# Channel attention with two sequences in turns on the halves of TensorE, and 28 identity transposes in the tail

**Profile.** The page is one execution under the profiler, slowest core; times in us unless marked ns, Lnnn a source line. Parts: engine busy times, 40 slices in busy tenths (PEclk is TensorE's granted clock), DMA queues, the critical chain, the costliest instruction groups (busy, mean ns, idle before and its releaser), DMA issues.

```text
span 416.2 us, 10398 instructions; the slowest of 8 cores (413.3 to 416.2 us)
## 1 busy us (share of the span) xinstructions
PE 376.2 (90%) x4242; PEld 324.0 (78%) x4242; DVE 257.4 (62%) x529; ACT 229.3 (55%) x432; POOL 137.0 (33%) x185
## 2 busy tenths in 40 slices
PE   5877869868999999989999999999899999989697
PEld 4765756747898767678988989888679898788597
DVE  6869697797847555646534466338476456764742
ACT  3685843745676455647364464644475455744652
POOL 2493332741140400517541342435273411210300
PEclk9889998998999999999999999999999999999999
DMA  7637140211114300434412404322231011111001
GB/s 205 237 98 211 49 145 9 41 64 52 53 52 130 114 10 0 106 98 126 131 38 92 128 2 128 101 79 78 77 103 54 2 52 52 53 53 52 2 2 50
DMA packets 9999, 32.51 MB, mean 78 GB/s; under 512 B 1440, under 2 KB 3168, under 8 KB 9952
## 3 DMA queue, kind: packets, MB, share of 16 engines
q1 hardware_dynamic: 9952, 31.85, 25.8%
HBM read 30.27 MB, written 0.52 MB: 74 GB/s over the span
## 4 chain that ended last, share of the span: by engine, by line
PE 65%; DVE 15%; issue 7%; ACT 6%; POOL 3%; DMA 2%; SPq 0%; POOLq 0%; ACTq 0%; DVEq 0%
PE bank L495 33%; PE bank L908 8%; PE bank L741 6%; PE bank L861 4%; PE bank L888 3%; DVE inv_heads L1446 2%; PE bank L796 2%; PE bank L815 2%; DMA columns<-in_columns 2%; PE bank L874 1%; DVE x_norm L1373 1%; POOL rstd L1743 1%; POOL probs L1788 1%; ACT chain_hi L1017 1%; DVE probs L1435 1%
## 5 line engine op out<-in xcount | busy, mean ns | idle before, releaser
L1810 POOL TENSOR_TENSOR probs_wide<-exp_wide,inv_sum 128x256 f32<-128x256 f32 x32 | 20.6, 646 | 93.3 <-DVE inv_sum L1619 93.3
L1766 POOL TENSOR_TENSOR kv_lo<-kv_raw,kv_hi 128x256 fp32r<-128x256 f32 x44 | 36.5, 861 | 28.7 <-ACT kv_hi L1023 28.7
L1330 DVE TENSOR_TENSOR chain_lo<-chain_raw,chain_hi 128x1024 fp32r<-128x1024 f32 x28 | 36.8, 1316 | 13.8 <-ACT chain_hi L1017 13.7
L495 PE MATMUL bank<-xT_hi,chain_hi 128*128 128x256 f32 (+1 forms) x148 | 39.7, 350 | 4.3 <-ACT q_wide L1222 2.5
L495 PE MATMUL bank<-xT_lo,chain_hi 128*128 128x256 f32 (+1 forms) x148 | 37.1, 333 | 1.1 <-DVE xT_lo L1387 1.1
L495 PE MATMUL bank<-xT_hi,chain_lo 128*128 128x256 f32 (+1 forms) x148 | 36.6, 329 | 0.0
L1607 DVE TENSOR_REDUCE row_max<-bank 128x4 f32<-128x260 f32 x32 | 13.2, 414 | 37.5 <-PE bank L861 37.5
L1222 ACT ACTIVATE q_wide<-bank,columns 128x512 f32<-128x512 f32 x32 | 22.0, 687 | 25.6 <-PE bank L495 24.2
L1743 POOL TENSOR_TENSOR rstd<-rstd,minus_half 128x2 f32<-128x2 f32 x14 | 10.2, 729 | 76.4 <-DVE rstd L1366 76.4
L1017 ACT ACTIVATE chain_hi<-chain_raw 128x1024 fp32r<-128x1024 f32 x28 | 29.4, 1050 | 6.6 <-DMA chain_raw<-in_chain 6.2
L495 PE MATMUL bank<-kv_hi,cT_hi 128*128 128x256 f32 x128 | 27.3, 295 | 5.1 <-DVE early_store L1344 1.9
(11 more groups left out here) (190 smaller groups left out, 1016.3 us busy)
## 6 DMA issues: line engine op xcount, KB each, us to landing
chain_raw<-in_chain SPq DMA_DIRECT2D x28, 512.0 KB, 4.8
kv_raw<-in_kv SPq DMA_DIRECT2D x11, 768.0 KB, 5.1
contexts<-in_kv SPq DMA_DIRECT2D x5, 768.0 KB, 5.5
v_there<-v_here SPq DMA_DIRECT2D x8, 128.0 KB, 3.1
rows<-in_rows SPq DMA_DIRECT2D x1, 640.0 KB, 6.5
contexts<-in_ctx SPq DMA_DIRECT2D x2, 256.0 KB, 3.4
x_norm<-in_xT SPq DMA_DIRECT2D x1, 512.0 KB, 8.8
early_store<-in_ctxT SPq DMA_DIRECT2D x1, 512.0 KB, 10.8
```

What stands on the lines that cost most here:

```text
L495: mm = pe.matmul(to, stationary(left, k), moving(right, k), start=(n == 0 and k == 0), stop=(n == len(parts) - 1 and k == depth - 1))
L1330: nc.vector.tensor_tensor(chain_lo[:, at, :], chain_raw[:, b % CHAIN_RAW, :], chain_hi[:, at, :].bitcast(F32), ALU.subtract).then_inc(chai ...
L1766: last = nc.gpsimd.tensor_tensor(kv_lo[:, at, part], raw_of(u)[:, part], kv_hi[:, at, part].bitcast(F32), ALU.subtract)
L1810: nc.gpsimd.tensor_tensor(probs_wide[:, h % 2, :, :], exp_wide[:, h % 2, :, 0:SEQ], inv, ALU.mult).then_inc(w_normed, 1)
```

**Starting point.**

| | before |
|---|---|
| median of 3 runs | 419.04 us (418.2 to 419.09) |
| profiled execution, its own time | 418.03 us |
| span of its slowest core (core 4) | 416.2 us |
| spans of all cores | 413.3 to 416.2 us |
| PE busy | 376.2 us (90% of the span) |
| DVE, ACT, POOL busy | 257.4, 229.3, 137.0 us |
| mean granted TensorE clock by core | 0.975 to 0.988 |
| channel stage on core 4 | about 134 to 171 us |

**Reference program.**

```python
x = _L0_xattn_ref(x, ctx, ...)   # attention over 16 heads of 16, gated residual
x = _L1_xattn_ref(x, ctx, ...)   # attention, then an MLP (256 -> 1024 -> 256), tanh gelu
x = _L2_xattn_ref(x, ctx, ...)   # attention over channels: see below
x = _L3_xattn_ref(x, ctx, ...)   # two wide attentions (16 heads of 128), then an MLP

def _L2_xattn_ref(x_c, x_s, Wn, bn, Wm, bm, Wl, bl, Wo, bo):   # per sequence: (64, 256)
    Mn = _conv1x1(Wn, bn, _inorm(x_c))
    Mm = _conv1x1(Wm, bm, _inorm(x_s))
    A = softmax(einsum('bct,bcs->bts', Mn, Mm), axis=-1)       # 256 x 256 a sequence
    Ml = _conv1x1(Wl, bl, x_s)
    Mo = einsum('bcs,bts->bct', Ml, A)
    return _conv1x1(Wo, bo, Mo) + x_c
```

**Modification.** The scores of the two sequences of a tile are issued together, their matmuls alternating between the two halves of TensorE's rows, into two PSUM banks; the attention products of a tile likewise alternate between the two halves of its columns. The slots at which scores and attention products stand are moved accordingly, and the waits now ask for both sequences of a tile. In the tail, 16 transposes of the identity stand ahead of the transposes of the normalised first half, and 12 behind them.

```diff
-            def channel_score(b):
-                u, t, s = b // 4, b // 2 % 2, HALVES[b % 2]
+            def channel_scores(pair):
+
+                u, t = pair // 2, pair % 2
                 pe.wait_ge(front_read[u], front_use(u, "query") + 1)
-                wait_count(pe, c_exped, b - 1)
-                if b == 0:
+                wait_count(pe, c_exped, 2 * pair)
+                if pair == 0:
                     pe.wait_ge(activated, 2 * STEPS)
                 for k in range(CT):
-                    mm = pe.matmul(score_banks[b % 2][:, k * D:(k + 1) * D], channel_query[s, u, t, k * P:(k + 1) * P],
-                                   channel_key[s, u, t, :], start=True, stop=True)
-                mm.then_inc(c_scored, 1)
+                    for bank, s in zip(score_banks, HALVES):
+                        mm = pe.matmul(bank[:, k * D:(k + 1) * D], channel_query[s, u, t, k * P:(k + 1) * P],
+                                       channel_key[s, u, t, :], start=True, stop=True)
+                        if k == CT - 1:
+                            mm.then_inc(c_scored, 1)
...
-            def channel_attend(b):
-                u, t, s = b // 4, b // 2, HALVES[b % 2]
-                pe.wait_ge(c_turned_read, b + 1)
+            def channel_attend(t):
+
+                pe.wait_ge(c_turned_read, 2 * (t + 1))
                 pe.wait_ge(mlp_added, min(t, 1) + 1)
                 wait_count(pe, c_added, t - 1)
                 for k in range(CT):
-                    mm = pe.matmul(channel_out_banks[t % 2][s, 0:D], channel_value[:, u, t % 2, k, s],
-                                   channel_probsT[:, b % 2, k, :], start=(k == 0), stop=(k == CT - 1))
-                mm.then_inc(c_attended, 1)
+                    for half, s in enumerate(HALVES):
+                        mm = pe.matmul(channel_out_banks[t % 2][s, 0:D], channel_value[:, t // 2, t % 2, k, s],
+                                       channel_probsT[:, half, k, :], start=(k == 0), stop=(k == CT - 1))
+                        if k == CT - 1:
+                            mm.then_inc(c_attended, 1)
 
             def channel():
                 for slot in range(UNITS + 3):
-                    if slot < UNITS:
-                        channel_score(slot)
+                    if slot == 0:
+                        channel_scores(0)
                     if slot == 0:
                         mlp_step(0, 2 * STEPS + 1)
                     elif slot == 3:
                         channel_query_of(1)
                     fill("channel", slot)
+                    if slot in (2, 4, 6):
+                        channel_scores(slot // 2)
+                    if slot in (4, 6, 8, 10):
+                        channel_attend(slot // 2 - 2)
                     if 2 <= slot < UNITS + 2:
                         channel_turn(slot - 2)
-                    if slot >= 3:
-                        channel_attend(slot - 3)
                     if slot == 9:
                         turn_normal("x3", 0, x_norm)
...
                 if i == 1:
+                    keep_busy(16)
                     turn_normal("x5", 0, x_norm)
+                    keep_busy(12)
+
+            def keep_busy(count):
+
+                pe.wait_ge(w_turned_read, 2 * HEAD_PAIRS)
+                for _ in range(count):
+                    pe.transpose(turn_bank[:, 0:P], ident[:, :], ident[:, :])
```

**Effect.** Faster: a run takes 0.54% less time than it did.

| | before | after |
|---|---|---|
| median | 419.04 us (5 runs, 418.2 to 419.18) | 416.62 us (5 runs, 415.28 to 416.86) |
| after to before | | 0.9946, 95% interval 0.9933 to 0.9959 |
| profiled execution, its span | 418.03 us, 416.2 us | 416.86 us, 415.1 us |
| PE busy on the page | 376.2 us | 371.8 us |

A forecast was written before the change was run, and what follows sets the result against it. TensorE was taken to bound the channel stage: 419.0 - 8.3 (overlap) + 3.0 (new waits, imperfect overlap) + 0.4 (tail) = 414.1 us, stated as 414.2 us, range 411.2 to 418.0 us.

The forecast's parts named there:

- The overlap: Channel stage: a pair of sequences costs little more than one, saving at most 8.3 us on scores and attention products.
- The new waits: Channel stage: scores wait for both exponents, last two attention products for a transpose's copy; with imperfect overlap 3 us.
- Passing on: Wide stage, bound by TensorE too: it should pass on the 5.3 us left of the channel stage's saving.
- The 16 and 12 transposes: Tail: sixteen take 1.8 us in a 0.83 us gap, delaying x5's transposes about 0.9 us; twelve cost nothing.
- The clock: Tail: 1.7 us can come back on cores where the granted clock fell; core 4, the slowest, only pays.
- the tail's total: Tail: net effect of the added transposes and the returning clock, +0.4 us.

**Why the direction was right and the size half of the forecast.**

The main cause of the measured outcome: scores and attention products of two sequences now overlap and free 8.2 us of TensorE in the channel stage, and 5.3 us of that turned into new waits of TensorE inside the same stage, which shrank from 36.1 to 33.55 us on every core. The tail's transposes then took back 0.45 to 0.7 us. The measured median went from 419.04 to 416.62 us, where 414.2 was forecast.

- **The overlap: right.** The forecast was that a pair costs little more than one sequence, at most 8.3 us less. A pair took 1.06 and 1.02 us where one sequence took 1.06 and 1.01 us, 8.2 us less over the stage. With one full-array transpose between the two sequences of a pair the overlap vanished, and the stage took 41.25 us. The Trainium skill, "TensorEngine Tiling (Array Packing)", section "Key Properties", states that different tiles of the array can load weights and multiply in parallel; the 1.06 us for 8 records agrees. It was not the alternation that did it: with the sequences of a pair one after the other the stage took the same 33.5 us, and two of a pair's 8 records started within its first 0.14 us, where one did when a sequence stood alone. The Trainium skill, "TensorE: Matmul & The Clock Gate", section "Part 3: Packing small matmuls — row/col tiling", has matmuls start and end strictly in program order. The two early starts, and all 8 records in 1.07 us although the program has all four of one half first, do not fit that, and the measurement decides.
- **The new waits: right in kind, mis-sized, and partly the wrong ones. This is the step that failed.** The forecast put them, with what the overlap would lack, at 3 us: scores waiting for both exponents of the pair before, and late attention products waiting for transposes to be copied out. The first did not happen (TensorE's idle time ahead of scores is 0.0 us). The second did, at about 1.8 us with the transposes of x3. What was overlooked is what the removed products had been covering. Pieces of keys and values share one PSUM bank and now stand back to back, or wait for a copy that VectorE's fixed order puts late: 2.8 us of waits, from 0.8 us. And the second query product waited 1.56 us for a norm that VectorE's fixed order put behind a maximum. Together they measured 5.3 us of new waits, and 0.35 us more in the records around them. With a second bank for four of the pieces the stage fell to 30.9 to 31.3 us and the kernel to 0.9903 of before (0.9872 to 0.9934); with the norm ahead of the maximum the stage fell to 32.85 us. Both show that the waits, not the overlap, held the missing gain.
- **Passing on: right.** From the channel stage to the tail both kernels take 215.0 to 215.2 us.
- **The 16 and 12 transposes: right in what they cost.** The 16 were to delay x5's transposes by 0.9 us and the 12 to cost nothing. x5's transposes came 0.76 us later, and the products behind them started 2.41 us after them, where it had been 2.47 us. On the two cores whose clock had not fallen before, the tail grew from 28.07 to 28.75 us, 0.7 us.
- **The clock: mis-sized, and the tail's total right by luck.** The forecast let 1.7 us come back on cores whose granted clock was 0.72 over 6 us, which is over half of that stretch at the lower of the clock's two levels, 1.2 GHz; TensorE had waited 0.83 and 1.82 us around x5's transposes ahead of it (on two cores with the same waits the clock did not fall there). It put the tail at +0.4 us. The clock did come back, 1.00 on all cores, but it was worth 0.22 us: before, tails with the lower clock took 28.29 us and those without 28.07 us. With the new channel stage and no transposes two cores whose clock fell a little earlier even took 28.06 us, so there it cost nothing. The +0.4 us came near the measured +0.45 to +0.7 us only because it lay between a gain and a cost that were both forecast too large. The reason for the small gain stands in the two kinds of core before. On a core at full clock TensorE waited for VectorE at the end of that stretch:

```profile
394.15 0.36 PE L741 MATMUL bank<-chain_hi,hidden_hi 128*128 128x256 f32 x1 [1.03 <-DVE hidden_lo L1523]
```

On core 0, where pairs of products stood 0.43 us apart instead of 0.24 for a while, the same product followed without a wait:

```profile
390.03 0.63 PE L495 MATMUL bank<-xT_hi,chain_hi 128*128 128x256 f32 x2
...
393.99 0.28 PE L741 MATMUL bank<-chain_hi,hidden_hi 128*128 128x256 f32 x1
```

The low clock ate a wait of 1.03 us, so most of it had cost nothing. The transposes alone, on the kernel before, gave 1.0014 of its time (0.9996 to 1.0032) and tails of 28.75 us.

What stays open: the share of each wait in the 5.3 us once the others are gone, since taking one away made others longer in both runs that tried it. Which of the 28 transposes keep the clock up was not tried either.

**What to carry to other kernels.**

Before taking work off an engine that is busy throughout, list what that work was covering: each copy out of a shared bank and each norm of another engine that now finds nothing in between becomes a wait, here 5.3 of 8.2 us, and a second bank took as much off the stage on most cores (2.7 us) as the whole overlap had (2.55 us). A granted clock below one costs only what the engine does not wait away afterwards: compare stage lengths of cores with and without it (28.29 and 28.07 us) before paying for filler, which cost 0.45 to 0.7 us here. For products on different halves of TensorE it was enough to issue them side by side.

**What the runs showed of the hardware that was not expected.**

Products on two halves of TensorE overlapped fully though the program issued all of one half's first: 8 records in 1.07 us, in turns or not. One transpose of 128 columns, which uses the whole array, between two groups on halves took 0.26 us of the chain, where transposes behind one another take 0.11 us (16 in 1.75 us). The Trainium skill, "TensorEngine Tiling (Array Packing)", section "Key Properties", says that changing the tiling mode drains the engine; the 0.15 us more agree with that. Transposes of the identity were work enough to hold the clock: in the six profiled kernels with all 28 of them the granted clock stayed at 1.00 through the tail on every core, and without them it fell on six of eight cores before and on all eight with the new channel stage alone.
